# Two graph layers on one core: where the first stage's table stores are issued and in what order its steps run

**Trace summary.** One profiled execution on the slowest core, in us unless ns is written; L12 is line 12 of the kernel. 1 busy time (PEld: TensorE's weight loads), 2 busy tenths in 40 slices (PEclk: granted clock), 3 DMA queues, 4 the chain that ended last, 5 costly groups with the idle time before them and its releaser, 6 DMA issues. The chain is left out here.

```text
span 18245.0 us, 363864 instructions
## 1 busy us (share of the span) xinstructions
PE 7678.6 (42%) x33299; PEld 6915.0 (38%) x33300; DVE 3705.8 (20%) x4254; ACT 2971.1 (16%) x13733; POOL 13098.1 (72%) x13775
## 2 busy tenths in 40 slices
PE   4443044444444444444445344444444444444443
PEld 2331044444444443343343343434334333343332
DVE  4225711111111111111112111111111111111113
ACT  2001011111111111111111111111111111111111
POOL 4773775777777777777774777777777777777774
PEclk7556555555555555555556555555555555555555
DMA  3213100000000000000002200000000000000001
GB/s 111 53 52 96 13 8 7 8 8 8 8 8 8 8 8 8 8 8 8 8 8 53 24 8 8 8 8 8 8 8 8 8 8 8 8 8 8 8 8 12
DMA packets 811843, 307.11 MB, mean 17 GB/s; under 512 B 509877, under 2 KB 779563, under 8 KB 809153
## 3 DMA queue, kind: packets, MB, share of 16 engines
q0 software_dynamic: 441536, 164.46, 8.2%
q1 hardware_dynamic: 315453, 126.54, 3.0%
q10 hardware_dynamic: 53142, 1.88, 0.2%
HBM read 207.94 MB, written 87.17 MB: 16 GB/s over the span
## 5 line engine op out<-in xcount | busy, mean ns | idle before, releaser
L121 POOL DMA_INDIRECT l_rows<-table,l_idx x12870 | 12228.5, 950 | 4502.7 <-issue 3925.9
L1150 PE MATMUL l_ps<-l_rows,l_hot 128*128 x28160 | 6319.5, 375 | 136.1
L1150 PEld LDWEIGHTS l_ps<-l_rows,l_hot 128*128 128x128 f32 x28160 | 6139.3, 331 | 462.2 <-issue 462.2
L1116 ACT ACTIVATE l_rows<-l_rows,all_big 128x16 f32<-128x16 f32 x13282 | 2728.2, 293 | 13022.6 <-DMA l_rows<-table,l_idx 7045.1
L1147 PE MATMUL l_ps<-l_zero 1*128 1x128 bf16 x1760 | 457.9, 260 | 8902.1 <-issue 8888.0
L1147 PEld LDWEIGHTS l_ps<-l_zero 1*128 1x128 bf16 x1760 | 174.4, 99 | 9040.0 <-issue 9040.0
L1178 DVE TENSOR_TENSOR all_big<-all_big,l_ps 128x128 f32 x1760 | 506.4, 288 | 13222.6 <-PE l_ps L1150 13222.6
L1184 DVE TENSOR_TENSOR l_hot<-l_ps,all_local 128x1024 f32<-128x1024 f32 x1760 | 2124.9, 1218 | 50.4 <-issue 50.0
L121 POOL DMA_INDIRECT s_rows<-table,s_idx x832 | 785.0, 943 | 318.9 <-issue 253.2
L591 PEld LDWEIGHTS s_ps<-s_rows,s_hot 128*128 128x128 f32 x1792 | 382.7, 324 | 85.8 <-issue 85.6
L591 PE MATMUL s_ps<-s_rows,s_hot 128*128 x1792 | 413.7, 424 | 0.0
(11 more groups left out here) (184 smaller groups left out, 1497.0 us busy)
## 6 DMA issues: line engine op xcount, KB each, us to landing
l_rows<-table ACTq DMA_DIRECT2D x26368, 0.1 KB
l_rows<-table SPq DMA_DIRECT2D x26368, 0.1 KB
l_rows<-table,l_idx POOLq DMA_INDIRECT x12870, 2.4
table<-midt_out SPq DMA_DIRECT2D x49, 512.0 KB, 3.3
table<-x1t_out SPq DMA_DIRECT2D x48, 512.0 KB
table<-ed_out SPq DMA_DIRECT2D x48, 320.0 KB
s_rows<-table,s_idx POOLq DMA_INDIRECT x832, 2.5
idx_d<-ed_typ SPq DMA_DIRECT2D x2, 3328.0 KB
```

The lines of the kernel that those rows point to most:

```text
L121: pool.indirect_dma_start(out=out[:, j, :], out_offset=None, in_=table, in_offset=bass.IndirectOffsetOnAxis(ap=idx[:, j:j + 1], axis=0)).t ...
L1116: last = nc.scalar.activation(at, at, ACT.Copy, scale=env.big0[:, bass.ds((i * RING + b) * SPAN + j, 1)])
L1150: last = nc.tensor.matmul(sums[g % 2][:, bass.ds((v % GROUP) * FEAT, FEAT)], hot[:, g % 2, j, :], rows[:, bass.ds(v // GROUP, 1), :].rearr ...
```

**Timings so far.**

| what | us |
|---|---|
| median of 3 runs (range) | 18338.87 (18289.29 to 18340.29) |
| the profiled execution: its time, and the span of the trace | 18246.83, 18245.0 |
| GpSimd busy over the span | 13098.1 (72%) |
| GpSimd, 832 fetches of layer 0 (L121, `s_rows`): busy, mean of one, idle before them | 785.0, 0.943, 318.9 (253.2 of it "issue") |
| VectorE, clearing `acc0` (L601) and `rows` (L603) | 6.1, 13.7 |
| ScalarE, 49 pairs of table copies (L299, L300): busy | 28.7, 13.4 |

**Computes.**

```python
def _L0_gnn_ref(x, W, Bv, src, dst, edge_types):
    xr = x.reshape(6250, 8, -1)
    msg = einsum('eoi,eib->eob', W[edge_types - 1], xr[src])
    y = segment_sum(msg, dst, num_segments=6250)
    yb = segment_sum(Bv[edge_types - 1], dst, num_segments=6250)
    return (y + yb[:, :, None]).reshape(50000, -1)

def _L1_gnn_ref(embed, W1, root1, b1, W2, root2, b2, edge_index, edge_type):
    src, dst = (edge_index[0], edge_index[1])
    h = relu(rgcn_conv(embed, src, dst, edge_type, W1, root1, b1))
    h = rgcn_conv(h, src, dst, edge_type, W2, root2, b2)
    return log_softmax(h, axis=1)

x = layernorm(x + _L0_gnn_ref(x, W, Bv, src, dst, edge_type_6))
x = layernorm(x + _L1_gnn_ref(x, W1, root1, b1, W2, root2, b2, stack([src, dst]), edge_type_8))
```

**Patch.** The 49 table stores are issued from ScalarE, each right behind the copies that fill its buffer, and no longer from SyncE. TensorE does two table tiles before the count matmul and not eight. The second index list is computed after five of the eight parts, and its 13 batches are turned in groups of 5, 5 and 3 ahead of parts 5, 6 and 7, and no longer after all of them. In `stage_sum0`, VectorE clears the row buffer in four parts ahead of everything else, GpSimd waits for the part that it will write, and SyncE loads the first index blocks at once; TensorE starts when all is cleared.

```diff
@@ -61,7 +61,8 @@
 GATES = 220
 
 PARTS = 8
-EARLY = 8
+EARLY = 2
+IDX1_AFTER = 5
 TPW = 7
 SETS = WINS0 // TPW
 CHUNK = TPW * CH
@@ -230,11 +231,6 @@
             load_list(sp, typ6, env.type6, type6_in)
             load_list(sp, typ8, env.type8, type8_in)
 
-            for t in range(WINS0):
-                rows = TAIL0 if t == WINS0 - 1 else P
-                sp.wait_ge(read_out, t + 1)
-                sp.dma_start(table0[t * P:t * P + rows, :], out[0:rows, t % 2, :]).then_inc(stored[t % 2], 16)
-
             sp.wait_ge(tables_ready, 1)
             for to, frm in ((env.step_d, step_v), (env.step0_d, step_v0)):
                 sp.dma_start(to.rearrange("(p j) -> p j", j=SPAN), frm[0:SPANS, :]).then_inc(tables_out, 16)
@@ -298,6 +294,9 @@
                     act.wait_ge(stored[t % 2], 16 * (t // 2))
                 nc.scalar.copy(out[:, t % 2, 0:512], mul_ps[t % 2][:, 0, :])
                 nc.scalar.copy(out[:, t % 2, 512:width], mul_ps[t % 2][:, 1, 0:width - 512]).then_inc(read_out, 1)
+                act.wait_ge(read_out, t + 1)
+                rows = TAIL0 if t == WINS0 - 1 else P
+                act.dma_start(table0[t * P:t * P + rows, :], out[0:rows, t % 2, :]).then_inc(stored[t % 2], 16)
 
             def turned_lists(to, done, a, z):
                 view = to[:, :].rearrange("q (p k) -> q k p", k=PER)
@@ -319,10 +318,13 @@
             turned_lists(typ6, 0, 0, 6)
             local_slots(2)
             turned_lists(typ6, 0, 6, batches)
-            for b in range(3, PARTS):
+            for b in range(3, IDX1_AFTER):
                 local_slots(b)
             act.wait_ge(idx1_ready, 1)
-            turned_lists(typ8, batches, 0, batches)
+            for b in range(IDX1_AFTER, PARTS):
+                a = (b - IDX1_AFTER) * 5
+                turned_lists(typ8, batches, a, min(a + 5, batches))
+                local_slots(b)
 
         @block.tensor
         def _(pe):
@@ -382,9 +384,12 @@
             turn_lists(idx0_ready, 0, 0, 6)
             local_slots(2)
             turn_lists(idx0_ready, 0, 6, batches)
-            for b in range(3, PARTS):
+            for b in range(3, IDX1_AFTER):
                 local_slots(b)
-            turn_lists(idx1_ready, batches, 0, batches)
+            for b in range(IDX1_AFTER, PARTS):
+                a = (b - IDX1_AFTER) * 5
+                turn_lists(idx1_ready, batches, a, min(a + 5, batches))
+                local_slots(b)
 
         @block.vector
         def _(dve):
@@ -497,6 +502,13 @@
             dve.sem_inc(idx0_ready, 1)
 
             for b in range(PARTS):
+                if b == IDX1_AFTER:
+                    dve.wait_ge(wide_turned, batches)
+                    dve.wait_ge(type8_in, 48)
+                    st(nc.vector.scalar_tensor_tensor(flat[:, :], src[:, :], float(RELS), typ8[:, :],
+                                                      ALU.mult, ALU.add))
+                    st.wait()
+                    dve.sem_inc(idx1_ready, 1)
                 dve.wait_ge(got_in[b], 16 * part)
                 st(nc.vector.tensor_tensor(
                     got[0:SPANS, b % 2, :, :].bitcast(F32), got[0:SPANS, b % 2, :, :],
@@ -504,12 +516,6 @@
                     ALU.subtract))
                 st.wait()
                 dve.sem_inc(got_ready, 1)
-
-            dve.wait_ge(wide_turned, batches)
-            dve.wait_ge(type8_in, 48)
-            st(nc.vector.scalar_tensor_tensor(flat[:, :], src[:, :], float(RELS), typ8[:, :], ALU.mult, ALU.add))
-            st.wait()
-            dve.sem_inc(idx1_ready, 1)
 
 
 def stage_sum0(nc, env):
@@ -541,6 +547,8 @@
 
         @block.sync
         def _(sp):
+            sp.sem_inc(free, 2)
+
             def body(b, turn, k):
                 sp.wait_ge(free, k + 1)
                 sp.dma_start(idx[:, b, :], env.idx0_d[:, bass.ds(k * SPAN0, SPAN0)]).then_inc(idx_in[b], 16)
@@ -548,9 +556,8 @@
 
         @block.gpsimd
         def _(pool):
-            pool.wait_ge(start, 1)
-
             def body(b, turn, k):
+                pool.wait_ge(start, b + 1)
                 pool.wait_ge(idx_in[b], (turn + 1) * 16)
                 pool.sem_inc(claimed, 1)
                 for u in range(UNITS0):
@@ -570,8 +577,7 @@
 
         @block.tensor
         def _(pe):
-            pe.wait_ge(start, 1)
-            pe.sem_inc(free, 2)
+            pe.wait_ge(start, RING0 + 1)
 
             def body(b, turn, k):
                 for g in range(per):
@@ -597,11 +603,12 @@
 
         @block.vector
         def _(dve):
+            for b in range(RING0):
+                nc.vector.memset(rows[:, b * SPAN0:(b + 1) * SPAN0, :], 0.0).then_inc(start, 1)
             nc.vector.memset(zero[:, :], 0.0)
             nc.vector.memset(env.acc0[:, :, :], 0.0)
-            nc.vector.tensor_copy(iota_ps[:, 0:P], env.lane_id[:, :])
-            nc.vector.memset(rows[:, :, :], 0.0).then_inc(start, 1)
-            dve.wait_ge(start, 1)
+            nc.vector.tensor_copy(iota_ps[:, 0:P], env.lane_id[:, :]).then_inc(start, 1)
+            dve.wait_ge(start, RING0 + 1)
             dve.sem_inc(added, 2)
 
             def body(b, turn, k):
```

**Effect.** Run time stayed within half a per cent, down by 0.22%.

The changed kernel takes 18285.93 us (median of 13 runs, 18282.86 to 18289.32); the kernel before, run beside it, 18338.51 us (13 runs). The ratio is 0.9978, with a 95% interval of 0.997 to 0.9987: 52.6 us between the medians, 0.29%. The 13 runs of the kernel before are of two kinds: 10 between 18335.75 and 18340.85 us and 3 between 18280.94 and 18289.29. The changed kernel has one kind only. The profiled execution of before, 18246.83 us, had quicker gathers in the large layers (GpSimd's 12870 fetches were busy 12228.5 us there and 12260.5 in the profile after), so stretches of the first stage are compared here, not the spans.

What follows compares the result with a forecast made beforehand. GpSimd's fetches were taken to bound layer 0 from 318.82 us on, so an earlier first fetch is the gain: about 48 us in the first stage plus 22 us, 70 us in all; forecast 18265 us, 8 in 10 between 18205 and 18318.

Steps and rivals of the forecast that it cites:

- The second list between the fetches: First stage's tail: the second list, some 28 us with computation and waits behind the last part, goes between the parts.
- The clearing in parts: Start of layer 0: fetching begins about 6 us after the barrier instead of 28, about 22 us gained.
- The earlier destination fetches: First stage: fetches start near 111 instead of 150.38 us, table ends near 165, last fetch 21 us earlier.
- The sum of 70 us: Whole gain before layer 0's first fetch: about 48 us for the first stage plus about 22 us at layer 0's start.
- faster by over 0.3%: Whole program: the outcome given chance 0.66, against 0.31 for within 0.3% and 0.03 for slower by over 0.3%.

**Why the prediction came near the time with a wrong step in it.**

The runs of the kernel before fall into two kinds some 55 us apart: longer ones, in which the tiles of layer 0's table run slowly on TensorE, and shorter ones, in which they run quickly. The median is one of the longer kind.

The main cause of the measured 52.6 us: the second index list no longer trails the destination fetches, and layer 0's first fetch no longer waits for a full clear and a late index load. With these two parts of the change alone, the kernel ran 42.6 us (shorter kind of run) and 43.9 us (longer kind) below the kernel before. The other two parts, the stores on ScalarE's queue and the count matmul after two tiles, brought 7.7 us between the medians when they were made alone, with a ratio of 1.0004 (0.9993 to 1.0015), and 11.5 us against the longer kind. Point by point:

- **The second list between the fetches** was put at 28 us. From the start of the last destination fetch to VectorE's first instruction of the next stage it was 38.7 us in a long run of the kernel before (306.25 to 344.97) and is 14.4 us now (304.63 to 319.04): 24 us, near the forecast. But the prediction let the list in between the parts for nothing. From the first part behind the table to the last fetch it is 68.3 us now (236.33 to 304.63) and was 62.3 us in the long run of before (243.91 to 306.25), so 6 us go back, and 18 us remain.
- **The clearing in parts** was put at 22 us. From that first instruction to the first fetch of layer 0 it was 27.9 us (344.97 to 372.84) and is 4.45 us (319.04 to 323.49): 23 us. Right.
- **The earlier destination fetches** were put at 21 us, because the table was to end near 165 us at 2.0 us per tile. This step failed. The fetches did start at 111.51 and not at 150.38 us, but only two parts fit ahead of the table's end, as the prediction said, and the table ended at 235 us: its tiles took 3.59 us each, start to start. Against a long run of before the table ended 7.6 us earlier, the list took 6 of these, and the last fetch moved from 306.25 to 304.63 us. Against the traced quick run (252.14) it moved 52 us the other way.
- **Why the tiles were slow.** In the traced run the first store behind the count matmul was issued at 61.49 us and the copy that needs its buffer ran at 78.77, while the edge lists were still loading. In that time TensorE idled 13.32 us, its granted clock fell from 1.00 to 0.50 (2.4 to 1.2 GHz), and a tile's 512-column multiply went from 1.02 to 1.92 us and stayed there to the end of the table. With the second type list loaded after the table, the traced run had no such wait, kept 1.02 us and ended the table at 157 us (median 18208.13 us, 99 us below the kernel before; four runs of seven were quick). With six unused matmuls behind the wait the traced run came to 1.02 us and ended the table at about 180 us (median 18206.96 us, 100 us below). ScalarE issued all stores in both, so the issue is not the cause. The wait is one of two ways to slow tiles: in two other traces with the count matmul after two tiles, one with the stores and the count matmul moved alone and the one with the six matmuls, the clock had not risen behind the count matmul in the first place. Which way each of the 13 timed runs of the changed kernel went is not known; all took about the same time.
- **The base was the other kind of run.** The profile of before that the sum rests on had quick tiles behind the count matmul, but 10 of its 13 timed runs took 18335.75 to 18340.85 us and 3 took 18280.94 to 18289.29. A trace of the longer kind shows slow tiles, a table that ends at 243 us and a first fetch of layer 0 at 372.84. The six unused matmuls put into the kernel before left only the shorter kind (10 runs, 18248.93 to 18258.03 us, against 18305.83 in the median). Measured from the longer kind, the change gains mainly the list and the clearing; measured from the shorter kind (18282.17 us, the median of its 3 runs), it gains nothing.
- **The predicted time**, 18265 us, was 21 us too low, and the measured one is within its range, 18205 to 18318. That it came so near is luck: two errors nearly cancel. The sum of 70 us puts the first fetch of layer 0 near 249 us (318.82 less 70); it came at 323.49, some 75 us later. But the time the sum was taken from, 18338.87 us, belongs to runs whose first fetch is near 372.84 us, 54 us later than in the trace that the sum was worked out from. Also, 70 us off 18338.87 is 18269 and not 18265; the prediction gives no reason for the other 4 us. The likeliest outcome named, faster by over 0.3%, was missed narrowly, at 0.22% by the ratio and 0.29% by the medians.

The Trainium skill's page "TensorE: Matmul & The Clock Gate" says in Part 1, on the clock gate, that "the default state is throttled, and activity releases the throttle". The first half agrees with the multiplies of about 2.07 us at the start of these traces. The second half needs care here: through 155 us with TensorE shown as busy 154.71 us, the clock was not released, and where six plain matmuls were put in behind the wait, the multiply went to 1.02 us behind those 6.74 us of work. The Trainium skill's page "DMA: Bandwidth & Descriptors", section "Issuing engines are not separate DMA queues", says that DMAs of all issuing engines run on the same DMA engines and interleave; the trace agrees, with the store from ScalarE's own queue 17.3 us from its issue to the copy behind it while SyncE's lists were loading.

What stays open: what in the table's mix of multiplies, weight loads and small bias matmuls keeps the clock from rising; why the clock rises behind the count matmul in some runs and not in others, and whether that matmul is what raises it, since no run left it out; and what the longer runs of the two best variants did (two of seven and three of seven), of which there is no trace.

**What to carry to other kernels.**

Before work is moved ahead of a wait, look at what TensorE's clock did behind that work: here the pace of 41 tiles changed right behind an instruction of 1.67 us in one traced run and not in another, a matter of 55 us. Read the speed from the duration of one matmul form on either side of the wait, and compare the profiled time with every timed run before a sum is built on a single trace. Here the work taken out of the stage's tail and out of the next stage's start brought 42.6 and 43.9 us, whichever way the tiles ran in the middle of the stage.

**What the runs showed of the hardware that was not expected.**

- TensorE's clock stayed at its lower level through 155 us in which the trace shows it busy 154.71 us, with 3.59 us per tile; behind six matmuls of 128x512 in float32 (6.74 us in one kernel, 8.28 in the other) the same tiles took 2.01 us.
- The same instructions went with a rise of the clock in some runs and not in others: behind the 1.67 us count matmul the multiply took 1.02 us from the second tile on in the traced run of before, and 1.92 us in another run of the same kernel.
- The profile's granted clock column read 1.00 over stretches whose multiplies took 1.92 us (98 to 242 us in a long run of the kernel before); the column could not be used there without the durations.
